# Four layers on one core: weight conversions moved between stages, second buffers, and an earlier gather

### What does this kernel compute?

```python
x = x + 0.6 * sigmoid(si + sj + b) + 0.4 * layernorm(x)        # first layer's mixing (si, sj from ctx)
h = layernorm(x)
scores = sigmoid(h @ gate_w)                                   # 2048 tokens x 32 experts
topk_w, topk_i = top_k(scores, 6); topk_w /= sum(topk_w)
g = einsum('td,edf->tef', h, wg); u = einsum('td,edf->tef', h, wu)
routed = einsum('tef,efd,te->td', silu(g) * u, wd, combine)    # combine: topk_w at the chosen experts
shared = silu(h @ sg) * (h @ su) @ sd
x = x + routed + shared                                        # three more layers follow
```

### What was edited?

The first layer's block makes 4 conversions in place of 12 and the shared block 24 in place of 16, three a unit. In the shared block the halves of the activated products have two buffers each, so that ScalarE waits for the down products of unit m - 2 and not of m - 1. The raw weights lie in the buffer with gate and up apart, 4 x 192 floats in one run for each partition in place of four runs of 192. The lower 64 partitions of the last low half of the down weights are zeroed once and no longer written (six instructions of `pack_lo` in place of five), and the last down product runs over 128 rows in place of 64. In the expert stage the gather is issued for unit u + 4 in place of u + 3.

```diff
@@ -224,7 +224,7 @@
             return w[:, at:at + 2 * D].rearrange("p (h e) -> p h e", h=2)
 
         def raw_up(n):
-            return raw[n % 2][:, 0:KC * 2 * F].rearrange("p (c g f) -> p c g f", c=KC, g=2)
+            return raw[n % 2][:, 0:KC * 2 * F].rearrange("p (g c f) -> p c g f", c=KC, g=2)
 
         def raw_down(n):
             return raw[n % 2][:, KC * 2 * F:RAW].rearrange("p (h e) -> p h e", h=2)
@@ -232,10 +232,11 @@
         raw_in = [sem("raw_in_even"), sem("raw_in_odd")]
         pack_hi_done = sem("pack_hi_done")
         pack_lo_done = sem("pack_lo_done")
+        pad_zeroed = sem("pad_zeroed")
         packed = [sem("packed_even"), sem("packed_odd")]
         shared_w = [None, None]
 
-        FIRST_SHARED = 15
+        FIRST_SHARED = 7
 
         def expert_of(n):
             return n if n < FIRST_SHARED else n - 2
@@ -252,7 +253,7 @@
             if n >= JOBS:
                 return
             if n >= 2:
-                sp.wait_ge(pack_lo_done, 5 * (n - 1))
+                sp.wait_ge(pack_lo_done, 6 * (n - 1))
             if is_shared(n):
                 cols = slice((n - FIRST_SHARED) * F, (n - FIRST_SHARED + 1) * F)
                 wg, wu, wd = L0_ffn_sg[:, cols], L0_ffn_su[:, cols], L0_ffn_sd[cols, :]
@@ -269,7 +270,9 @@
             if is_shared(n):
                 return
             e = expert_of(n)
-            sp.wait_ge(pack_lo_done, 5 * n + 5)
+            sp.wait_ge(pack_lo_done, 6 * n + 6)
+            if e < 2:
+                sp.wait_ge(pad_zeroed, 2)
             sp.dma_start(packed_d[e], packed_into(n)).then_inc(packed[e % 2], 16)
 
         def pack_hi(act, n):
@@ -293,7 +296,8 @@
                               (l16[:, :, P:2 * P], f[:, :, 1, 0:P], h16[:, :, P:2 * P]),
                               (l16[:, :, 2 * P:2 * P + 64], f[:, :, 0, P:F], h16[:, :, 2 * P:2 * P + 64]),
                               (l16[:, :, 2 * P + 64:3 * P], f[:, :, 1, P:F], h16[:, :, 2 * P + 64:3 * P]),
-                              (down_part(w, 1), raw_down(n), down_part(w, 0))):
+                              (down_part(w, 1)[:, 0, :], raw_down(n)[:, 0, :], down_part(w, 0)[:, 0, :]),
+                              (down_part(w, 1)[0:64, 1, :], raw_down(n)[0:64, 1, :], down_part(w, 0)[0:64, 1, :])):
                 dve.scalar_tensor_tensor(out=o, in0=i0, scalar=W_SCALE, in1=i1, op0=ALU.mult,
                                          op1=ALU.subtract).then_inc(pack_lo_done, 1)
 
@@ -428,6 +432,8 @@
 
             @block.vector
             def _(dve):
+                for w in pack:
+                    dve.memset(down_part(w, 1)[64:P, 1, :], 0.0).then_inc(pad_zeroed, 1)
                 dve.wait_ge(small_in, 160)
                 dve.wait_ge(consts_done, 5)
                 dve.tensor_scalar(wj_rep[:], ones[:], w0[:, 1:2], None, ALU.mult).then_inc(wj_done, 1)
@@ -470,8 +476,8 @@
         scores_done = sem("scores_done")
         h_stored = sem("h_stored")
 
-        def l0_job(b, i):
-            return SETUP_JOBS + 3 * b + i
+        def l0_job(b):
+            return SETUP_JOBS + b
 
         with ExitStack() as scope, nc.Block() as block:
             def sbl(name, shape, dt=F32):
@@ -557,35 +563,29 @@
                         act.activation(halves[:, t, 0:D], xn[:, t, :], ACT.Copy).then_inc(h_hi_done, 1)
 
                 act.wait_ge(x_in, 16 * B)
-                pack_hi(act, l0_job(0, 0))
                 opened(0)
                 for b in range(B):
                     rows(b)
-                    pack_hi(act, l0_job(b, 1))
                     if b + 1 < B:
                         opened(b + 1)
                     for i in range(2):
                         act.wait_ge(hT_ready, 4 * b + i + 1)
                         act.activation(hT_hi[:, 2 * i:2 * i + 2, b * S:(b + 1) * S],
                                        pH[i][:].rearrange("p (c s) -> p c s", c=2), ACT.Copy).then_inc(hT_hi_done, 1)
-                    pack_hi(act, l0_job(b, 2))
+                    pack_hi(act, l0_job(b))
                     act.wait_ge(logits_ready, b + 1)
                     act.activation(scores[:, b * TPB:(b + 1) * TPB, :].rearrange("p t e -> p (t e)"),
                                    pL[:, 0:TPB * E], ACT.Sigmoid).then_inc(scores_done, 1)
-                    if b + 1 < B:
-                        pack_hi(act, l0_job(b + 1, 0))
 
             @block.sync
             def _(sp):
                 for b in range(B):
-                    for i in range(3):
-                        load_raw(sp, l0_job(b, i) + 2)
-                        store_packed(sp, l0_job(b, i))
-                        if i == 0:
-                            sp.wait_ge(h_hi_done, TPB * b + TPB)
-                            sp.wait_ge(h_lo_done, TPB * b + TPB)
-                            sp.dma_start(h_rows.rearrange("(t p) w -> p t w", p=P)[:, b * TPB:(b + 1) * TPB, :], halves)\
-                                .then_inc(h_stored, 16)
+                    sp.wait_ge(h_hi_done, TPB * b + TPB)
+                    sp.wait_ge(h_lo_done, TPB * b + TPB)
+                    sp.dma_start(h_rows.rearrange("(t p) w -> p t w", p=P)[:, b * TPB:(b + 1) * TPB, :], halves)\
+                        .then_inc(h_stored, 16)
+                    load_raw(sp, l0_job(b) + 2)
+                    store_packed(sp, l0_job(b))
                 sp.wait_ge(h_stored, 16 * B)
 
             @block.gpsimd
@@ -626,7 +626,6 @@
 
                 input_statistics(0)
                 input_scales(0)
-                pack_lo(dve, l0_job(0, 0))
                 first_sum(0)
                 for b in range(B):
                     l0_out.shifts(dve, b)
@@ -634,16 +633,13 @@
                         input_statistics(b + 1)
                         input_scales(b + 1)
                     rows_lo(b)
-                    pack_lo(dve, l0_job(b, 1))
                     if b + 1 < B:
                         first_sum(b + 1)
                     for i in range(2):
                         dve.wait_ge(hT_ready, 4 * b + 2 + i + 1)
                         dve.tensor_copy(hT_lo[:, 2 * i:2 * i + 2, b * S:(b + 1) * S],
                                         pH[2 + i][:].rearrange("p (c s) -> p c s", c=2)).then_inc(hT_lo_done, 1)
-                    pack_lo(dve, l0_job(b, 2))
-                    if b + 1 < B:
-                        pack_lo(dve, l0_job(b + 1, 0))
+                    pack_lo(dve, l0_job(b))
 
         first.close()
 
@@ -671,7 +667,7 @@
         ROUTE_JOBS = range(FIRST_SHARED, FIRST_SHARED + 3)
 
         def shared_jobs(m):
-            return range(FIRST_SHARED + 3 + 2 * m, FIRST_SHARED + 5 + 2 * m)
+            return range(FIRST_SHARED + 3 + 3 * m, FIRST_SHARED + 6 + 3 * m)
 
         with ExitStack() as scope, nc.Block() as block:
             def sbl(name, shape, dt=F32):
@@ -703,9 +699,9 @@
             silu_c = sbl("silu_c", [P // 2, S])
             prod_a = sbl("prod_a", [P, S])
             prod_c = sbl("prod_c", [P // 2, S])
-            acta_hi = sbl("acta_hi", [P, S], F16)
-            acta_lo = sbl("acta_lo", [P, S], F16)
-            actc = sbl("actc", [P, S], F16)
+            acta_hi = [sbl(f"acta_hi{i}", [P, S], F16) for i in range(2)]
+            acta_lo = [sbl(f"acta_lo{i}", [P, S], F16) for i in range(2)]
+            actc = [sbl(f"actc{i}", [P, S], F16) for i in range(2)]
             pU = psum_banks(scope, "sharedU", 3)
             pY = psum_banks(scope, "sharedY", 4)
             pRank = psum_banks(scope, "route", 1)[0]
@@ -725,11 +721,12 @@
                     pe.wait_ge(added, TPB * (m - 1) + t + 1)
                 w = shared_w[m // GB]
                 tok = slice(t * P, (t + 1) * P)
-                pe.matmul(pY[t][:], acta_hi[:, tok], down_part(w, 0)[:, 0, :], start=True, stop=False)
-                pe.matmul(pY[t][:], acta_hi[:, tok], down_part(w, 1)[:, 0, :], start=False, stop=False)
-                pe.matmul(pY[t][:], acta_lo[:, tok], down_part(w, 0)[:, 0, :], start=False, stop=False)
-                pe.matmul(pY[t][:], actc[:, tok], down_part(w, 0)[:, 1, :], start=False, stop=False)
-                pe.matmul(pY[t][:], actc[0:64, tok], down_part(w, 1)[0:64, 1, :], start=False, stop=True)\
+                hi, lo, c16 = acta_hi[m % 2], acta_lo[m % 2], actc[m % 2]
+                pe.matmul(pY[t][:], hi[:, tok], down_part(w, 0)[:, 0, :], start=True, stop=False)
+                pe.matmul(pY[t][:], hi[:, tok], down_part(w, 1)[:, 0, :], start=False, stop=False)
+                pe.matmul(pY[t][:], lo[:, tok], down_part(w, 0)[:, 0, :], start=False, stop=False)
+                pe.matmul(pY[t][:], c16[:, tok], down_part(w, 0)[:, 1, :], start=False, stop=False)
+                pe.matmul(pY[t][:], c16[:, tok], down_part(w, 1)[:, 1, :], start=False, stop=True)\
                     .then_inc(down_ready, 1)
 
             @block.gpsimd
@@ -776,7 +773,7 @@
                 for m in range(SHARED):
                     n, g = m // GB, m % GB
                     if g == 0:
```

(24 more changed lines are left out.)

### Where does the old version spend its time?

One profiled execution on the slowest core, in us unless ns is written; L12 is line 12 of the kernel. 1 busy time (PEld: TensorE's weight loads), 2 busy tenths in 40 slices (PEclk: granted clock), 3 DMA queues, 4 the chain that ended last, 5 costly groups with the idle time before them and its releaser, 6 DMA issues. The chain is left out here.

```text
span 2748.6 us, 41634 instructions
## 1 busy us (share of the span) xinstructions
PE 1700.0 (62%) x14980; PEld 939.4 (34%) x14980; DVE 1923.8 (70%) x3298; ACT 1257.2 (46%) x1736; POOL 562.7 (20%) x673
## 2 busy tenths in 40 slices
PE   4215758788788788820043326876545868678766
PEld 2111215555565555510021211214311524345433
DVE  4777556778877788767566641127869999999865
ACT  4642334555555455510001100106677877777564
POOL 0005724444544444414100010000000000000000
PEclk7557878999999899965566667878855555555578
DMA  7765766666666564348400022000121010000001
GB/s 235 272 250 170 268 249 238 226 218 212 235 212 214 186 230 145 116 151 285 138 0 0 0 76 102 0 0 16 58 111 47 3 47 3 2 2 2 2 16 46
DMA packets 125724, 328.54 MB, mean 120 GB/s; under 512 B 23874, under 2 KB 76994, under 8 KB 107024
## 3 DMA queue, kind: packets, MB, share of 16 engines
q1 hardware_dynamic: 79972, 267.62, 26.9%
q0 software_dynamic: 28720, 50.69, 5.8%
q10 hardware_dynamic: 16896, 8.39, 1.1%
HBM read 258.01 MB, written 101.97 MB: 131 GB/s over the span
## 5 line engine op out<-in xcount | busy, mean ns | idle before, releaser
L129 PE MATMUL moeU<-xT,weights 128*128 128x256 f16 x960 | 272.1, 283 | 46.2 <-DVE moe_prod_c L1195 45.0
L2334 DVE TENSOR_TENSOR probs_lo<-probs 128x2048 f16<-128x2048 f32 x128 | 285.1, 2284 | 9.7 <-ACT probs L2273 9.7
L2273 ACT ACTIVATE probs<-pX 128x1024 f32<-128x1024 f32 x256 | 251.3, 1023 | 73.6 <-PE pX L2214 57.0
L130 PE MATMUL moeU<-xT,weights 128*128 128x256 f16 x960 | 271.7, 283 | 0.0
L131 PE MATMUL moeU<-xT,weights 128*128 128x256 f16 x960 | 271.2, 283 | 0.0
L1216 DVE MAX8 sim_top<-dn_t 128x8 f32<-128x512 f32 x320 | 222.4, 695 | 37.7 <-DVE dn_t L1206 2.0
L1122 ACT ACTIVATE xT<-moeT 128x1024 f16<-128x1024 f16 x160 | 163.8, 1024 | 150.0 <-PE moeT L1055 147.6
L1025 POOL DMA_INDIRECT choice_rows<-out_rows,scatter_at x160 | 163.8, 1023 | 322.3 <-ACT out_rows L1143 275.9
L2263 ACT ACTIVATE s<-pX 128x1024 f16<-128x1024 f32 x192 | 183.6, 1022 | 69.3 <-PE pX L2194 68.7
L129 PEld LDWEIGHTS pX<-values_hi,probs 128*128 128x128 bf16 x2048 | 167.3, 104 | 121.0 <-DVE probs_lo L2334 101.8
L1219 DVE MATCH_REPLACE8 dn_t<-sim_top,dn_t 128x512 f32<-128x512 f32 x304 | 205.6, 676 | 0.8 <-issue 0.6
(11 more groups left out here) (415 smaller groups left out, 4143.8 us busy)
## 6 DMA issues: line engine op xcount, KB each, us to landing
weights<-packed_weights SPq DMA_DIRECT2D x80, 1280.0 KB, 6.1
choice<-choice_rows SPq DMA_DIRECT2D x16, 1536.0 KB, 8.5
packed_weights<-learned SPq DMA_DIRECT2D x16, 1280.0 KB, 7.2
packed_weights<-pack_odd SPq DMA_DIRECT2D x16, 1280.0 KB
learned<-in_L_ffn_wg_dram SPq DMA_DIRECT2D x32, 384.0 KB
learned<-in_L_ffn_wu_dram SPq DMA_DIRECT2D x32, 384.0 KB
learned<-in_L_ffn_wd_dram SPq DMA_DIRECT2D x32, 256.0 KB
learned<-in_L_ffn_wd_dram SPq DMA_DIRECT2D x64, 128.0 KB
```

What stands on the lines that cost most here:

```text
L129: pe.matmul(out, lhs_hi, rhs_hi, start=first, stop=False)
L130: pe.matmul(out, lhs_hi, rhs_lo, start=False, stop=False)
L2273: act.activation(probs[(2 * j + odd) % 4][:, 2 * half:2 * half + 2, :], pX[n % 3][:], ACT.Exp, scale=DH ** -0.5).then_inc(exp_done, 1)
L2334: dve.tensor_tensor(probs_lo[h % 3][:], probs[h % 4][:], probs_top[h % 4], ALU.subtract)\
```

### How fast was the old version?

| what | value |
|---|---|
| median of the runs | 2745.11 us |
| the profiled execution, its time and its span | 2750.69 us, 2748.6 us |
| TensorE busy over the span | 1700.0 us, 62% |
| VectorE busy over the span | 1923.8 us, 70% |
| ScalarE busy over the span | 1257.2 us, 46% |
| shared expert's block | about 240 to 404 us |
| expert stage | about 404 to 1180 us |

### What was expected?

The prediction took transfers to pace the kernel's front and VectorE to become the expert stage's limit. Its sum was 2745 - 50 (expert stage) - 35 (first layer) + 44 (shared block) = 2704 us, range 2660 to 2742 us.

### Did it help?

Faster: a run takes 0.54% less time than it did.

The changed kernel takes 2738.94 us (median of eleven runs, 2731.89 to 2741.84), the kernel before 2751.68 us beside it. The ratio is 0.9946, with a 95% interval of 0.9929 to 0.9963: faster by half a per cent, not by the one and a half that were forecast. The time still lies inside the stated range, 3 us from its slow end. The profiled execution took 2740.78 us, with a span of 2738.0 us.

A forecast was written before the change was run, and what follows sets the result against it.

The forecast's parts named there:

- 50 us saved in the expert stage: Expert stage: gathering one unit earlier removes most of TensorE's 44.2 us wait per 400; 80 units give back 50 us.
- 35 us saved in the first layer: First layer: with four of twelve conversions left, its own ScalarE and VectorE chain takes over; 35 us saved, an estimate.
- 44 us lost in the shared block: Shared expert's block: going from 16 conversions in 164 us to 24 makes it 208 us, 44 more.
- 24 conversions at 7.6 us of transfers each: Shared expert's block: each conversion moves 2.62 MB at 345 GB/s, so the transfers alone need 184 us.
- the wait for the stores of the packed weights: Shared expert's block: this 22.3 us of ScalarE waiting grows with a third conversion a unit; no size given for the growth.
- TensorE's wait behind the additions: Shared expert's block: second buffers take away much of these 42.1 us, along with ScalarE's 63.9 us waiting for down products.
- VectorE would become the limit: Expert stage: once TensorE's wait for gathered rows mostly goes, VectorE limits, so 80 units give back 60 us at most.
- The 30.6 us: Expert stage: VectorE's waiting for the up products in 400 us, 0.75 us a unit; its search fills the rest.

### Why was the prediction wrong?

**Main cause of the small gain.** The move of eight weight conversions costs more than it saves. With the move undone and all else kept, the kernel takes 2694.8 us (0.9792 of the kernel before); with it, 2738.9 us (0.9946). Taking eight conversions out of the first layer's block saved 31.7 us, 4.0 us each. In the shared expert's block the eight added 232.3 - 164.0 = 68.3 us, 8.5 us each. The difference, 36.6 us, eats most of the 42.0 us that the expert stage gained. Most of the second price is transfers. One conversion moves 2.62 MB, which takes 7.4 us at the 352 GB/s that the transfer engines reach here while busy. In the shared block they are 0.79 busy even without the eight, so there is little idle time to take them up. In the first layer they went from 0.83 to 0.48 busy when the eight left. That the layer's own work on ScalarE and VectorE then sets its length is read off these shares; no run isolates it.

**Where the forecast gain went.** The forecast had 50 us saved in the expert stage, 35 us saved in the first layer and 44 us lost in the shared block, 41 us in all. The profiled executions have 42.0 and 30.1 us saved and 53.8 us lost, and another 7.8 us lost in a later stretch that the forecast put at nothing. The four misses are 8.0, 4.9, 9.8 and 7.8 us, all to the slow side.

**The step that failed is the growth of the shared block: 44 us forecast, 53.8 us measured.** The forecast set 24 conversions at 7.6 us of transfers each (184 us; the product is 182) and added 24 us for all else. It said that the wait for the stores of the packed weights would grow, but gave that wait no length of its own. It grew from 27.5 us (22.3 for the odd buffer, 5.2 for the even) to 92.5 us. With three conversions in a unit and two packed buffers, the unit's third conversion needs the first one's buffer back. One unit shows it: low halves done at 299.6 us, store issued at 302.1 because the next raw load is issued first, the buffer free for the third conversion at 310.3, and VectorE idle for 7.62 us. With a third packed buffer the block was 24.3 us shorter and the kernel took 2709.2 us. So two buffers in place of three cost more than the whole 9.8 us by which the term was short.

**The forecast that TensorE's wait behind the additions would go was wrong.** The second buffers of the activated products were to take away much of its 42.1 us. With them and the move undone it was 40.4 us, so they did not touch it; with the move it grew to 92.4 us, as three conversions in place of two then stand ahead of the additions in VectorE's program. What the second buffers and the other small parts did shorten is ScalarE's standing still ahead of the activated products, 68.3 us before and 36.8 us with the move undone. The 92.4 us cost less than they look: with the additions ahead of the third conversion the wait fell to 64.4 us and the block by 11.4 us only.

**The structure of the sum hid the loss.** It set the first layer's 35 us against a growth of 44 us counted from the old shared block. But the block would have shrunk to 164.0 us by the other parts of the change, 14.5 us less than before. Priced alone, the move stood at eight more conversions at 7.6 us, 61 us, against 35 us: a loss of 26 us by the forecast's own numbers. Measured it was 68.3 against 31.7 us.

**The forecast of the expert stage (50 us saved) was right in mechanism and near in size.** The gather was to be issued one unit earlier, so that TensorE would no longer wait for gathered rows and VectorE would become the limit. The stage went from 809.9 to 767.9 us. With the gather three units ahead again and the rest of the change kept it took 816.9 us (one run), so none of the gain is there without the longer lead. VectorE became the limit: in 400 us of the stage it stands still 1.7 us ahead of its products in place of 30.6, and TensorE waits 73.5 us for these products in place of 22.4. The 30.6 us had been read as waiting for the up products alone; 24.8 us of them were that, and 4.8 us were for ScalarE's silu.

**The forecast of the first layer (35 us saved) was near.** The shared block's first product came 30.1 us earlier.

**What was left out: the later stage.** The stretch from the sums of the chosen rows to the third layer's feed-forward took 642.1 us in place of 634.3, with the same code. The windows over its matmul chain, of the kernel before, the one after and the one with the move undone:

```profile
1673.00:1835.00 162.00, 134.90 (x332) 31.93 (x332) 25.05 (x48) 13.90 (x19) 1.59 (x3) 0.87 0.00 0
```

```profile
1655.00:1824.00 169.00, 141.81 (x332) 32.62 (x332) 25.09 (x48) 13.90 (x19) 1.59 (x3) 0.81 0.00 0
```

```profile
1615.00:1778.00 163.00, 135.41 (x335) 32.20 (x335) 25.42 (x49) 13.90 (x19) 1.60 (x3) 0.87 0.00 0
```

The mean granted clock was 0.87, 0.81 and 0.87 (a mixture of the levels of 1.2 and 2.4 GHz), and the chain took 162, 169 and 163 us. In all three TensorE had been busy for only 7 to 8 of the 40 to 44 us before it. In the runs of the other variants the stretch from the sums to the feed-forward took 631.9 us (third packed buffer), 637.9 us (gather three ahead) and 640.2 us (additions earlier), always with the same code. So the 7.8 us are no effect of the change that these runs can show: each figure is one execution, and the eleven executions of the changed kernel alone differ by 10.0 us in all. Why the share differs stays open.

**What stays open.** With a third packed buffer the transfer engines are 0.90 busy over the shared block and move 317 GB/s, so 317 / 0.90 = 352 GB/s when busy. The Trainium skill, "DMA: Bandwidth & Descriptors", section Specifications, puts the memory limit of a core at about 358 GB/s. The block's 352 GB/s lie just under it, but this case does not show it as a cap: a later stretch of the kernel before, in which weight loads make up nearly all of the traffic, moved 365 GB/s over 30 us with the engines 0.87 busy, 420 GB/s when busy.

```profile
1640.00:1670.00 30.00, 7.18 (x12) 1.41 (x12) 6.51 (x16) 0.00 (x0) 5.26 (x4) 0.56 0.87 365
```

Why the shared block's mixture of loads and stores moves less when busy is not known. How the second buffers, the layout and the padding share the 14.5 us that the shared block gains without the move was not tried apart, nor was issuing the store of the packed weights ahead of the next raw load.

### What carries over to other kernels?

Price a move of work by each place alone: what its removal frees there, and what it adds where it lands, with the other parts of the change already in. Work whose transfers hide behind other work is cheap where it is (4.0 us a conversion here) and dear in a block whose transfer engines are busy most of the time (8.5 us). And when a loop takes up one more item than it has buffers, follow one item through the timeline from the end of its use to the landing of its store, since that time can become a wait in each pass.

### What did the runs show of the hardware?

The raw loads in runs of 3 KB in place of 768 B hardly moved faster. Over the shared block with sixteen conversions, 228 to 400 us before and 228 to 390 us with the move undone, the queue's rows (packets, MB, share of the engines) are these:

```profile
q1 hardware_dynamic: 25562, 44.57, 74.7%
```

```profile
q1 hardware_dynamic: 12512, 44.57, 78.2%
```

The same 44.57 MB took 0.747 x 172 us = 128.5 us in the first and 0.782 x 162 us = 126.7 us in the second, 347 and 352 GB/s, with half the packets. The loads whose runs changed are 34 of 384 KB, 13.4 of the 44.57 MB; if the whole 1.8 us is theirs, it is about 5% of their time. The Trainium skill, "DMA: Bandwidth & Descriptors", section Specifications, says that transfers of at least 512 B reach line rate; the trace agrees as far as it goes, with 347 GB/s for a mixture of which 13.4 MB came in runs of 768 B.

The last down product, which ran over 64 rows, had a gap ahead of its weight load, most of which the padding to 128 rows closed. Rows of 500 to 900 us, before and with the gather three units ahead:

```profile
L1086 PEld LDWEIGHTS moeY<-weights,moe_actc 64*128 64x128 f16 x82 | 7.6, 93 | 34.9 <-issue 34.9
```

```profile
L1084 PEld LDWEIGHTS moeY<-weights,moe_actc 128*128 128x128 f16 x82 | 8.0, 98 | 9.7
```

The queue of weight loads stood idle for 34.9 / 82 = 0.43 us ahead of it before, and for 9.7 / 82 = 0.12 us after; the stage's time shows nothing of it, 809.9 us before and 816.9 us in that run.
